# Five of the eight output-weight loads wait for the last batch's V rows

## The diff under test

SyncE still issues the first three output-weight loads when the last keys are staged. Ahead of the fourth it waits until the four gathers of the last batch entry's V rows have landed. The loads, their order, sizes and places stay as they are.

```diff
+WO_EARLY = 3
...
         sp.wait_ge(staged, B - 1)
         for g in range(HK):
+            if g == WO_EARLY:
+                sp.wait_ge(v_in[(B - 1) % 2], 16 * KC * (B // 2))
             sp.dma_start(wo[:, REP * g:REP * (g + 1)], io["wo"][:, REP * g:REP * (g + 1)]).then_inc(wo_in[g], 16)
```

## The program it belongs to

```python
def attention(x, Wq, Wk, Wv, Wo, ..., k_cache, v_cache, block_table, cache_seqlens):
    q, k, v = x @ Wq.T, x @ Wk.T, x @ Wv.T          # 32 query heads, 8 key heads of 128
    q, k = rope(rmsnorm(q)), rope(rmsnorm(k))
    k_all = concatenate([k_cache[block_table], k])  # 512 cached keys and 32 new ones
    v_all = concatenate([v_cache[block_table], v])
    scores = where(valid, q @ k_all.T * SCALE, -1e30)
    o = softmax(scores) @ v_all
    return o @ Wo.T                                  # 4096 to 512
```

## Where the time went without the edit

| what | value |
|---|---|
| time, median of 3 runs | 407.16 us (406.48 to 407.69) |
| the profiled execution's own time | 407.84 us |
| its span, slowest core (core 6) | 406.0 us |
| spans of cores 0 to 7 | 404.5, 397.4, 405.4, 395.5, 403.5, 397.5, 406.0, 394.8 us |
| TensorE busy | 358.1 us, 88% of the span |
| DMA | 57.90 MB, mean 143 GB/s |

### Profiler output for the unedited kernel

How to read it: one execution, slowest core, us unless ns; L and a number is a source line. 1 busy time by engine, 2 the same in 40 slices (tenths; PEclk the granted TensorE clock), 3 DMA queues, 4 the chain that set the end, 5 groups by cost and what they waited for, 6 DMA issues and landing times.

```text
span 406.0 us, 6066 instructions; the slowest of 8 cores (394.8 to 406.0 us)
## 1 busy us (share of the span) xinstructions
PE 358.1 (88%) x2020; PEld 240.5 (59%) x2020; DVE 198.3 (49%) x584; ACT 185.2 (46%) x543; POOL 146.7 (36%) x263
## 2 busy tenths in 40 slices
PE   0125399999999999999999999999999789999996
PEld 0124264444444444476777777777877577777773
DVE  4952332445455451657676767676767624002001
ACT  3002021276988886445756666556766624000000
POOL 4877000266656535276363544536270000000000
PEclk9999999999999999999999999999999969999999
DMA  7967978999955405042606050413249960000000
GB/s 178 267 106 151 159 214 250 311 304 320 326 182 205 174 2 169 40 121 88 204 6 197 13 171 38 136 74 117 91 134 310 319 275 2 0 0 27 0 0 26
DMA packets 22144, 57.90 MB, mean 143 GB/s; under 512 B 2433, under 2 KB 11458, under 8 KB 19554
## 3 DMA queue, kind: packets, MB, share of 16 engines
q1 hardware_dynamic: 15890, 36.99, 31.4%
q0 software_dynamic: 5600, 19.43, 14.6%
q10 hardware_dynamic: 624, 1.10, 1.0%
HBM read 56.91 MB, written 0.61 MB: 142 GB/s over the span
## 4 chain that ended last, share of the span: by engine, by line
PE 44%; DMA 6%; POOL 2%; issue 1%; POOLq 1%; DVE 0%
PE bank L869 14%; PE bank L855 10%; PE bank L831 9%; DMA wqkv<-in_v_rows,v_idx 6%; PE bank L840 5%; PE bank L857 3%; PE bank L841 1%; POOL keys L730 1%; PE bank L811 1%; PE bank L877 0%; POOL wqkv L712 0%; POOLq L1114 0%; PE bank L819 0%; POOLq L725 0%; DVE x L1052 0%
## 5 line engine op out<-in xcount | busy, mean ns | idle before, releaser
L786 PE MATMUL bank<-wqkv,keys 128*128 128x512 f32 x192 | 86.1, 593 | 0.6 <-ACT keys L376 0.6
L855 PE MATMUL bank<-pt_t,wqkv 128*128 128x128 f32 x512 | 68.9, 278 | 4.1 <-DMA wqkv<-in_v_rows,v_idx 4.1
L948 ACT ACTIVATE sm_t<-sm_t,nm_t 128x544 f32<-128x544 f32 x64 | 47.9, 748 | 48.5 <-DVE nm_t L1030 47.5
L831 PE MATMUL bank<-keys,q 128*128 128x512 f32 x128 | 67.1, 607 | 0.0
L855 PEld LDWEIGHTS bank<-pt_t,wqkv 128*128 128x128 f32 x512 | 63.3, 195 | 5.2 <-issue 4.3
L730 POOL COPY keys<-wqkv 128x256 f32 x112 | 43.2, 438 | 57.3 <-issue 57.3
L956 ACT ACTIVATE pt_t<-bank 128x512 f32<-128x512 f32 x64 | 37.7, 588 | 50.9 <-PE bank L841 48.6
L786 PEld LDWEIGHTS bank<-wqkv,keys 128*128 128x128 f32 x192 | 34.8, 190 | 36.2 <-issue 36.2
L869 PE MATMUL bank<-wqkv,q 128*128 128x512 f32 x128 | 55.6, 595 | 0.0
L840 PEld LDWEIGHTS bank<-ident,sm_t 128*128 128x128 f32 x256 | 31.8, 142 | 36.8 <-issue 24.3
L1025 DVE CUSTOM_DVE_ANT_0 sm_t<-bank,rope,fmax_t 128x512 f32<-128x512 f32 x64 | 47.6, 744 | 6.7 <-PE bank L831 5.0
(11 more groups left out here) (153 smaller groups left out, 456.8 us busy)
## 6 DMA issues: line engine op xcount, KB each, us to landing
wqkv<-in_wqkv SPq DMA_DIRECT2D x11, 1024.0 KB, 8.0
wqkv<-in_k_pages SPq DMA_DIRECT2D x8, 1024.0 KB
wqkv<-in_wo SPq DMA_DIRECT2D x8, 1024.0 KB, 23.4
q<-kpad SPq DMA_DIRECT2D x4, 576.0 KB, 9.8
wqkv<-kpad SPq DMA_DIRECT2D x4, 576.0 KB, 9.0
wqkv<-in_wqkv ACTq DMA_DIRECT2D x1, 1024.0 KB
wqkv<-in_wb_t SPq DMA_DIRECT2D x1, 1024.0 KB, 11.1
keys<-in_xr SPq DMA_DIRECT2D x1, 512.0 KB, 5.9
```

The lines of the kernel that those rows point to most:

```text
L786: last = pe.matmul(pJ[u % len(pJ)].rearrange("p g d -> p (g d)"), m.x2t[:, t, c], weights[:, n % W_RING, c], start=(c == 0), stop=(c == LC ...
L831: pe.matmul(pS[i % 2][:], q_of(b, g), kg[b % K_RING][:, :, g], start=True, stop=True).then_inc(scored, 1)
L855: pe.matmul(out, vg[:, b % 2, c, D * g:D * (g + 1)], pt[:, j, P * c:P * (c + 1)], start=(c == 0), stop=False)
L948: act.activation(sm[:, i % 3], sm[:, i % 3], ACT.Exp, bias=nm[:, i % 3:i % 3 + 1], scale=SCALE, accum_out=den[:, i % 4:i % 4 + 1]).then_in ...
```

## Measured

Change in run time: -1.6%.

The changed kernel takes 400.64 us (median of 4 runs, 399.58 to 400.99). The kernel before, run beside it, takes 406.82 us. The ratio is 0.984, with a 95% interval of 0.980 to 0.988. The profiled execution took 400.77 us, and its slowest core is now core 3, with a span of 398.9 us.

A forecast was written before the change was run, and what follows sets the result against it. The prediction took TensorE to bound the stretch, idle until the last batch's V gather landed. Removing 4.1 us of wait and 2.4 us of slow products, 6.5 us from about 407 us, gave 400.7 us, between 399.2 and 403.6 us.

The forecast's parts named there:

- strongest rival: Last batch's V gather: three loads hold it as long as eight, time stays about 407 us; chance of within 0.3% 0.06.
- The landing: Last batch's V rows: 5.2 MB at 296 GB/s take 17.7 us, some 2 us for issue and landing, there near 318 us.
- the margin: Before the last batch's first weighing by V: V there near 318 us, TensorE wants it at 321.9 us.
- The sum: Last batch on TensorE: 4.1 us of wait for V plus 2.4 us of slow products behind it, 6.5 us in all.
- three groups of products: TensorE behind the V wait: 2.05 us where 0.89 is usual, 1.71 for 0.86, 0.85 for 0.44; 2.4 us to gain.
- The second term: TensorE products behind the V wait: granted clock is lower after idle time, which costs 2.4 us.
- The rival: Run with added products: pipeline refill keeps products behind the wait at 2.05 and 1.71 us, time 406.8 us or little more.
- The held loads cost nothing: Output projection: 5.2 MB held from 318 us are in by about 338 us, fourth load's weights reached near 346 us.

## Review

### Why the prediction was right

**The main cause.** The four gathers of the last batch's V rows (2.1 MB) shared the DMA engines with 8.4 MB of output weights, and TensorE waited for them. With three of eight loads ahead, V lands before TensorE comes to it. The wait of 2.3 to 5.3 us goes on every core, and with it the slow products that often follow it. The time fell from 406.82 to 400.64 us.

**It is the bytes beside the gather.** On core 6, from the first gather's issue to the landing of V, as the end of the wait for it shows (TensorE's, or that of the held loads):

| weight loads ahead | 0 | 3 | 6 | 8 |
|---|---|---|---|---|
| us to V's landing | 9.8 | 17.7 | 25.7 | 26.4 |

TensorE comes to V about 22.3 us behind that issue (321.91 - 299.61 on core 6 before). So 0 and 3 loads cost nothing and are alike in time, ratio 0.986 and 0.984; with 6 most of the loss is back, at 0.997. With eight loads cut to 3/8 of their bytes and no wait added, the ratio is 0.982, so it isn't the number of loads. That cut also made the loads' pieces smaller, and beside them the gather's share of the traffic rose. So that the bytes count rests on both together: whole loads of one size move the landing with each three that are added, and the number alone is ruled out. The prediction had named as its strongest rival that the gather keeps its own slow pace beside any weight load and lands near 326 us anyway; these runs end that.

The step from 6 to 8 is small since the last loads move behind the gather: in the kernel before, by the bytes of each queue on core 6, 6.1 of the 8.4 MB had moved when V landed at 326 us, and 2.3 MB came after it. While both queues had work they moved as many packets each: from 305 to 310 us 137 of the loads (0.99 MB) and 136 of the gather (0.51 MB), from 310 to 315 us 147 and 149. So the gather got a third of the bytes. The Trainium skill, "DMA: Bandwidth & Descriptors", section "Queues, rings and completion order", has each DMA engine taking turns packet by packet between the queues that have work. With whole loads the counts agree with that; with the cut loads they were not equal (822 and 316 from 305 to 310 us, core 6), and which packet followed which no run here shows.

**The landing was placed well,** with some luck. The prediction took 5.2 MB at 296 GB/s and 2 us for issue and landing, a figure with no row behind it, so 19.7 us from the first weight load. On core 3, the slowest, it took 19.9 us (297.78 to 317.69), 18.3 of them behind the first gather, and the margin was 4 us, as forecast. The rate was not steady, though: on core 6 it was 270, 390 and 270 GB/s in the three 5 us from 300 us. Across the cores V landed 14.7 to 18.3 us behind the first gather.

**The sum was 6.5 us.** On core 6 the stretch from the first gather's issue to the output projection fell from 42.2 to 35.3 us, by 6.9: the wait of 4.08 and 2.8 behind it. TensorE in the kernel before, core 6, behind the wait:

```profile
327.83 0.64 PE L857 MATMUL bank<-ptn_t,new_v 128*128 128x128 f32 x2
328.26 1.91 PE L831 MATMUL bank<-keys,q 128*128 128x512 f32 x2
329.97 1.06 PE L840 MATMUL bank<-ident,sm_t 128*128 128x128 f32 x4
330.82 0.42 PE L841 MATMUL bank<-ident,sm_t 128*32 128x128 f32 x1
331.03 1.21 PE L855 MATMUL bank<-pt_t,wqkv 128*128 128x128 f32 x8
332.07 0.39 PE L857 MATMUL bank<-ptn_t,new_v 128*128 128x128 f32 x2
```

The prediction had 2.4 for this, from three groups of products: 1.16, 0.85 and 0.41. The 1.16 is too large, because it sets the first group's length in the timeline (2.05) against a usual step of the chain (0.89). From start to start that group took 1.84 us (325.99 to 327.83), 0.95 over the usual 0.89, so the three lost 2.2. The other 0.6 it left out: 0.3 in the short products, 0.15 in the second weighing, and 0.16 by which a weighing usually starts before the product ahead of it has ended. So the sum came near by two errors that partly cancel. The time itself fell by 6.2 us.

**The second term is the clock.** The prediction blamed the slow products on a lower granted clock behind an idle TensorE. In the kernel before, a score product took 1.71 us where 0.86 is usual. The ratio of two is that of the clock's two levels, 2.4 and 1.2 GHz, and the granted clock of 320 to 330 us was 0.73 (the third figure from the right, core 6):

```profile
320.00:330.00 10.00, 5.92 (x25) 4.00 (x24) 3.96 (x14) 2.78 (x8) 0.00 (x0) 0.73 1.00 391
```

When TensorE was given 4.3 us of useless products in place of the wait, the granted clock stayed at 1.00, the products behind took their usual time, and the kernel took 403.5 us against 405.16. The rival, that the other engines' pipeline has to refill behind the wait, should have stayed slow there, since the useless products feed nothing. The Trainium skill, "TensorE: Matmul & The Clock Gate", part 1, says that idling gates the array's clock to half and activity restores it; the trace agrees in the two levels, but not every wait lowered the clock, as the last section tells.

**The held loads cost nothing,** as forecast. On core 3 they moved until about 334 us, the projection started at 334.71 us and waits load by load, and no wait for them shows. Even with all eight held, none does.

### What to carry to other kernels

A load that is needed late can delay a gather that is needed soon, although they lie on different queues; look at what shares the DMA engines in the microseconds ahead of the wait, and let only so many bytes go first that the urgent transfer lands in time. Beyond that margin, holding back more gained nothing here. A TensorE wait may cost more than its length, so compare the products behind it with the same products elsewhere.

### What the runs showed that was not expected

A wait of the same length doesn't always lower the clock. With six loads ahead, core 3 waited 3.39 us and lost 1.9 us more in slow products, while core 6 waited 3.35 us and lost 0.2. In the kernel before, two cores waited 2.3 us; one lost 1.9 us more behind it (stretch 39.5 us), the other 0.2 (37.8 us). Nor does it always fall at the same point. On that core 3 it fell after work had resumed: the first group of products behind the wait took 1.13 us, near its usual 1.06, and the next score product 1.67 where 1.02 is usual. On core 1 of the same execution, with a wait of 3.34 us, the first group was slow already, at 2.04 us. What decides it these runs don't show.
